# 512-column products in the plain blocks, row factors through DRAM in the last three, five weight sums a step later

**Trace summary.** The page is one execution under the profiler, slowest core; times in us unless marked ns, Lnnn a source line. Parts: engine busy times, 40 slices in busy tenths (PEclk is TensorE's granted clock), DMA queues, the critical chain, the costliest instruction groups (busy, mean ns, idle before and its releaser), DMA issues.

```text
span 757.4 us, 15715 instructions
## 1 busy us (share of the span) xinstructions
PE 737.0 (97%) x6218; PEld 610.5 (81%) x6218; DVE 546.7 (72%) x1066; ACT 345.7 (46%) x674; POOL 98.9 (13%) x137
## 2 busy tenths in 40 slices
PE   3999999999999999999999999999999999999998
PEld 2888889888578887888778887788878887688864
DVE  5467777888788775878667775777758776377747
ACT  5789756443254432553235442444325342233425
POOL 2211376763413000000000000000000000000000
PEclk9999999999999999999999999999999999999999
DMA  9877673756645444343533434343443333453302
GB/s 324 285 259 241 189 264 123 229 178 223 200 135 183 153 153 148 116 140 99 183 117 116 130 116 163 108 152 122 125 160 103 98 98 117 128 170 98 103 29 84
DMA packets 43929, 116.63 MB, mean 154 GB/s; under 512 B 4944, under 2 KB 5200, under 8 KB 42704
## 3 DMA queue, kind: packets, MB, share of 16 engines
q1 hardware_dynamic: 43856, 115.63, 47.6%
HBM read 98.83 MB, written 16.78 MB: 153 GB/s over the span
## 4 chain that ended last, share of the span: by engine, by line
PE 86%; DVE 5%; ACT 3%; issue 3%; DMA 1%; POOL 0%; SPq 0%; DVEq 0%; ACTq 0%
PE ps_v L525 16%; PE ps_v L526 15%; PE ps_v L527 15%; PE ps_y L626 12%; PE ps_g L526 8%; PE ps_g L525 8%; PE ps_g L527 8%; PE ps_v L690 1%; DMA sums<-in_up_t_dram 1%; DMA h<-in_x_rows_dram 1%; ACT g L733 1%; ACT w_hi L776 1%; DVE h L1053 0%; PE ps_m L609 0%; DVE xt L1004 0%
## 5 line engine op out<-in xcount | busy, mean ns | idle before, releaser
L525 PE MATMUL ps_v<-x_hi,w_hi 128*128 128x256 f16 x1216 | 332.0, 273 | 3.3 <-DVE ps_g L1036 1.3
L527 PE MATMUL ps_v<-x_hi,w_lo 128*128 128x256 f16 x1216 | 331.9, 273 | 0.0
L526 PE MATMUL ps_v<-x_lo,w_hi 128*128 128x256 f16 x1216 | 331.9, 273 | 0.0
L526 PE MATMUL ps_g<-x_lo,w_hi 128*128 128x256 f16 x640 | 174.8, 273 | 0.0
L527 PE MATMUL ps_g<-x_hi,w_lo 128*128 128x256 f16 x640 | 174.8, 273 | 0.0
L525 PE MATMUL ps_g<-x_hi,w_hi 128*128 128x256 f16 x640 | 174.8, 273 | 0.0
L715 ACT COPY ps_g<-ps_v 128x256 f32<-128x256 f32 x96 | 34.3, 357 | 230.7 <-PE ps_v L527 230.7
L525 PEld LDWEIGHTS ps_v<-x_hi,w_hi 128*128 128x128 f16 x1216 | 119.1, 98 | 21.4 <-DVE ps_g L1036 2.7
L526 PEld LDWEIGHTS ps_v<-x_lo,w_hi 128*128 128x128 f16 x1216 | 119.1, 98 | 15.7
L527 PEld LDWEIGHTS ps_v<-x_hi,w_lo 128*128 128x128 f16 x1216 | 119.1, 98 | 13.9
L726 ACT ACTIVATE g<-ps_g,w_unscale 128x512 f32<-128x512 f32 x128 | 87.3, 682 | 68.1 <-PE ps_g L527 68.0
(11 more groups left out here) (113 smaller groups left out, 581.7 us busy)
## 6 DMA issues: line engine op xcount, KB each, us to landing
w_lo<-w_lo_dram SPq DMA_DIRECT2D x96, 448.0 KB, 3.3
q<-in_up_t_dram SPq DMA_DIRECT2D x16, 512.0 KB, 5.1
xt<-in_x_cols_dram SPq DMA_DIRECT2D x8, 1024.0 KB, 5.2
res<-in_x_rows_dram SPq DMA_DIRECT2D x26, 256.0 KB, 3.6
out_dram<-res SPq DMA_DIRECT2D x26, 256.0 KB, 2.9
sums<-in_up_t_dram SPq DMA_DIRECT2D x12, 512.0 KB, 4.7
xs<-in_x_rows_dram SPq DMA_DIRECT2D x22, 256.0 KB, 3.8
w_lo_dram<-w_lo SPq DMA_DIRECT2D x16, 256.0 KB, 4.8
```

Of the source, the lines that this page charges most:

```text
L525: pe.matmul(to, w_hi[:, wh:wh + P], hi, start=start and kt == 0, stop=False, skip_group_check=True)
L526: pe.matmul(to, w_hi[:, wh:wh + P], lo, start=False, stop=False, skip_group_check=True)
L527: last = pe.matmul(to, w_lo[:, wl:wl + P], hi, start=False, stop=(kt == 1), skip_group_check=True)
```

**Old kernel.**

- time, median of 3: 760.05 us (759.47 to 760.5)
- profiled execution, its own time: 759.19 us
- its span: 757.4 us
- TensorE busy: 737.0 us (97%), granted clock 0.999
- VectorE busy: 546.7 us (72%)
- ScalarE busy: 345.7 us (46%)
- GpSimd busy: 98.9 us (13%)
- chain that ended last: TensorE 86%, VectorE 5%, ScalarE 3%, issue 3%
- landing of a 256 KB output store / x row load (median): 2.9 / 3.8 us

**Computes.**

```python
scale = cond @ norm_w.T + 1.0
ms = jnp.mean(x * x, axis=-1, keepdims=True)
h = x * (scale[:, None, :] * jax.lax.rsqrt(ms + EPS))
u = h @ up_w.T
val, gate = jnp.split(u, 2, axis=-1)
h = val * jax.nn.gelu(gate, approximate=False)
hq = act_quant(h)            # 127 / max|h| of the row, round, back
y = hq @ weight_quant(down_w).T   # ternary, scale mean|w|
return y + x
```

**Change tried.**

- In the plain blocks (steps 1 to 31; step 0 keeps the halves) two half-products with the same weights become one matmul of 512 columns. The x parts of these blocks are laid out so that the two halves are next to each other.
- For blocks 5, 6 and 7 the row factors are stored to DRAM, loaded back broadcast to all partitions, and put in order by a ScalarE copy. TensorE makes no transposes of them; the norms read SBUF. The waits on the norms ahead of ps_m's next use end with block 4.
- Weight sums 11 to 15 are handled in steps 34, 35, 37, 38 and 40 instead of 33, 34, 36, 37 and 39.
- The reduction of the down weights' sums (d_sum) moves from the end of VectorE's step 10 to its start.

```diff
-    SUM_AT = (20, 21, 22, 23, 24, 25, 26, 27, 28, 30, 31, 33, 34, 36, 37, 39)
+    SUM_AT = (20, 21, 22, 23, 24, 25, 26, 27, 28, 30, 31, 34, 35, 37, 38, 40)
+    RS_DRAM = 5
...
-        def x_at(c, k):
-            return ((c % 2) * NOP + (XT1 if k == XB12 else k)) * 2 * HB
+        def x_part(parts, c, k):
+            if c < 2:
+                at = (c % 2) * XO + (0 if k in (XB11, XB12) else 2) * TB
+                half = 0 if k in (XB11, XB21) else HB
+                return parts[:, at:at + 2 * TB].rearrange("p (a n) -> p a n", a=2)[:, :, half:half + HB]
+            at = ((c % 2) * NOP + k) * 2 * HB
+            return parts[:, at:at + 2 * HB].rearrange("p (a n) -> p a n", a=2)
...
+                if c > RS_DRAM and i < 2:
+                    sp.wait_ge(xn_ready, c * KT)
...
+            def store_rs(c):
+                sp.wait_ge(rs_ready, c + 1)
+                sp.dma_start(rs_dram[c].rearrange("(p i) -> p i", p=P), rs[:]).then_inc(rs_stored, 16)
+
+            def load_rs(c):
+                sp.wait_ge(rs_stored, 16 * (c - RS_DRAM + 1))
+                sp.dma_start(xs[:, 0, :], rs_dram[c].unsqueeze(0).to_broadcast([P, P * TT])).then_inc(rs_loaded, 16)
...
+                for c in range(RS_DRAM, NB):
+                    if n == rsqrt_at(c) + 2:
+                        store_rs(c)
+                    if n == rsqrt_at(c) + 3:
+                        load_rs(c)
...
+            def plain(n, op, xops, bank, start=False):
...
+                for kt in range(2):
+                    wh = wb(j) + (op * 2 + kt) * P
+                    wl = (n % LS) * WL + PAD + (op * 2 + kt) * P
+                    xa = (b % 2) * XO + (kt + (0 if XB11 in xops else 2)) * TB
+                    hi, lo = x_hi[:, xa:xa + TB], x_lo[:, xa:xa + TB]
+                    pe.matmul(bank, w_hi[:, wh:wh + P], hi, start=start and kt == 0, stop=False)
+                    pe.matmul(bank, w_hi[:, wh:wh + P], lo, start=False, stop=False)
+                    last = pe.matmul(bank, w_lo[:, wl:wl + P], hi, start=False, stop=not start and kt == 1)
                 return last
...
-                product(n, OA21, XB11, ps_v[:, n % NV, :], 0, start=True)
                 if n >= 1:
-                    product(n, OA21, XB12, ps_v[:, n % NV, :], 1)
+                    plain(n, OA21, (XB11, XB12), ps_v[:, n % NV, :], start=True)
                 if n >= NG:
                     pe.wait_ge(g_ready, n - NG + 1)
-                product(n, OA11, XB11, ps_g[:, n % NG, :], 0, start=True)
-                if n == 0:
+                if n >= 1:
+                    plain(n, OA11, (XB11, XB12), ps_g[:, n % NG, :], start=True)
...
             def direct_second(n):
+                if n >= 1:
+                    plain(n, OA12, (XB21, XB22), ps_g[:, n % NG, :]).then_inc(gate_ready, 1)
+                    plain(n, OA22, (XB21, XB22), ps_v[:, n % NV, :]).then_inc(val_ready, 1)
...
             def turn_max(b):
                 pe.wait_ge(h_max_ready, (b + 1) * J)
-                pe.wait_ge(xn_ready, min(b + 3, NB) * KT)
+                pe.wait_ge(xn_ready, min(b + 3, RS_DRAM) * KT)
...
-                for c in range(1, NB):
+                for c in range(1, RS_DRAM):
                     if n == spread_rs_at(c):
                         spread_rs(c)
...
+            def order_rs(c):
+                act.wait_ge(rs_loaded, 16 * (c - RS_DRAM + 1))
+                act.copy(xs[:, 1, :].rearrange("p (i q) -> p i q", i=TT),
+                         xs[:, 0, :].rearrange("p (q i) -> p i q", i=TT)).then_inc(rs_rows, 1)
...
+                for c in range(RS_DRAM, NB):
+                    if n == rsqrt_at(c) + 4:
+                        order_rs(c)
...
-                dve.scalar_tensor_tensor(out=xt[:, kt, :], in0=xt[:, kt, :], scalar=cs[:, at:at + 1], in1=ps_m[:],
+                rows = ps_m[:] if c < RS_DRAM else xs[:, 1, :]
+                dve.scalar_tensor_tensor(out=xt[:, kt, :], in0=xt[:, kt, :], scalar=cs[:, at:at + 1], in1=rows,
                                          op0=ALU.mult, op1=ALU.mult).then_inc(xn_ready, 1)
...
                     row_scales(b - 1)
+                if n == D_AT:
+                    dve.wait_ge(d_summed, ND)
+                    dve.tensor_reduce(d_sum[:], d_sums[:], AX.X, ALU.add).then_inc(d_sum_ready, 1)
...
-                if n == D_AT:
-                    dve.wait_ge(d_summed, ND)
-                    dve.tensor_reduce(d_sum[:], d_sums[:], AX.X, ALU.add).then_inc(d_sum_ready, 1)
```

More of the change, by code:

```diff
@@ L133, in sem @@
             return ctx.enter_context(nc.semaphore(name))
+        rs_dram = nc.dram_tensor("rs_dram", [NB, P * TT], F32, kind="Internal").ap()
         lo_dram = nc.dram_tensor("w_lo_dram", [J, P, WL], FP16, kind="Internal").ap()
@@ L203, in bass_cond_norm_geglu_bitlinear @@
         peak_top = sb("peak_top", [P, 2], BF16)
-        ident_top = x_lo[:, XT2 * 2 * HB:XT2 * 2 * HB + P].bitcast(BF16)
+        ident_top = x_lo[:, XB21 * 2 * HB:XB21 * 2 * HB + P].bitcast(BF16)
         ps_v = ctx.enter_context(nc.psum_tensor("ps_v", [P, NV, TB], F32))
@@ L257, in bass_cond_norm_geglu_bitlinear @@
         rs_rows = sem("rs_rows")
+        rs_stored = sem("rs_stored")
+        rs_loaded = sem("rs_loaded")
         xn_ready = sem("xn_ready")
@@ L522, in product @@
                     wl = (n % LS) * WL + PAD + (op * 2 + kt) * P
-                    xa = x_at(b, xop) + kt * HB
-                    hi, lo = x_hi[:, xa:xa + HB], x_lo[:, xa:xa + HB]
+                    hi, lo = x_part(x_hi, b, xop)[:, kt, :], x_part(x_lo, b, xop)[:, kt, :]
                     pe.matmul(to, w_hi[:, wh:wh + P], hi, start=start and kt == 0, stop=False, skip_group_check=True)
@@ L527, in product @@
                     last = pe.matmul(to, w_lo[:, wl:wl + P], hi, start=False, stop=(kt == 1), skip_group_check=True)
+                return last
+            def plain(n, op, xops, bank, start=False):
+                b, j = divmod(n, J)
+                for xop in xops:
+                    if (b, xop) not in met:
+                        met.add((b, xop))
+                        pe.wait_ge(x_hi_ready, made_at(b, xop))
+                        pe.wait_ge(x_lo_ready, made_at(b, xop))
+                for kt in range(2):
[6 more added lines that the diff above has]
+                    last = pe.matmul(bank, w_lo[:, wl:wl + P], hi, start=False, stop=not start and kt == 1)
                 return last
@@ L537, in direct_first @@
                     pe.wait_ge(h_ready, n - NV + 1)
-                product(n, OA21, XB11, ps_v[:, n % NV, :], 0, start=True)
                 if n >= 1:
-                    product(n, OA21, XB12, ps_v[:, n % NV, :], 1)
+                    plain(n, OA21, (XB11, XB12), ps_v[:, n % NV, :], start=True)
                 if n >= NG:
                     pe.wait_ge(g_ready, n - NG + 1)
-                product(n, OA11, XB11, ps_g[:, n % NG, :], 0, start=True)
-                if n == 0:
+                if n >= 1:
+                    plain(n, OA11, (XB11, XB12), ps_g[:, n % NG, :], start=True)
+                else:
+                    product(n, OA21, XB11, ps_v[:, n % NV, :], 0, start=True)
+                    product(n, OA11, XB11, ps_g[:, n % NG, :], 0, start=True)
                     product(n, OA21, XB12, ps_v[:, n % NV, :], 1)
-                product(n, OA11, XB12, ps_g[:, n % NG, :], 1)
+                    product(n, OA11, XB12, ps_g[:, n % NG, :], 1)
             def direct_second(n):
-                product(n, OA12, XB21, ps_g[:, n % NG, :], 0)
-                if n == 0:
+                if n >= 1:
+                    plain(n, OA12, (XB21, XB22), ps_g[:, n % NG, :]).then_inc(gate_ready, 1)
+                    plain(n, OA22, (XB21, XB22), ps_v[:, n % NV, :]).then_inc(val_ready, 1)
+                else:
+                    product(n, OA12, XB21, ps_g[:, n % NG, :], 0)
                     product(n, OA22, XB21, ps_v[:, n % NV, :], 0)
[L552 to L555, removed]
+                    product(n, OA12, XB22, ps_g[:, n % NG, :], 1).then_inc(gate_ready, 1)
+                    product(n, OA22, XB22, ps_v[:, n % NV, :], 1).then_inc(val_ready, 1)
             def first_pair(n):
@@ L762, in high @@
                     act.wait_ge(val_ready, (c - 1) * J)
-                at = x_at(c, k)
-                act.copy(x_hi[:, at:at + 2 * HB].rearrange("p (a n) -> p a n", a=2), operand(k)).then_inc(x_hi_ready, 1)
+                act.copy(x_part(x_hi, c, k), operand(k)).then_inc(x_hi_ready, 1)
             def weight_bound(j):
@@ L901, in low_first @@
             def low_first(k):
-                at = x_at(0, k)
                 pool.wait_ge(x_hi_ready, made_at(0, k))
                 pool.wait_ge(x_lo_ready, made_at(0, k) - 1)
-                pool.tensor_tensor(x_lo[:, at:at + 2 * HB].rearrange("p (a n) -> p a n", a=2), operand(k),
-                                   x_hi[:, at:at + 2 * HB].rearrange("p (a n) -> p a n", a=2),
+                pool.tensor_tensor(x_part(x_lo, 0, k), operand(k), x_part(x_hi, 0, k),
```

(3 more changed lines are left out.)

**Estimate beforehand.** TensorE was taken to bound the kernel, busy 97% of the span with 86% of the chain of waits. Wide products 2.2 + gaps 1.8 + row factors 1.3 = 5.3 us, 760.05 - 5.3 = 754.7 us, range 753.0 to 757.5.

**After the run.** The edit hardly moved the run time (-0.22%).

| | before | changed kernel |
|---|---|---|
| median of 13 executions each | 760.05 us (759.10 to 761.12) | 758.65 us (756.62 to 759.26) |
| ratio, 95% interval | | 0.9978 (0.9970 to 0.9987) |
| profiled execution, time / span | 759.19 / 757.4 us | 757.83 / 756.0 us |

The changed kernel is faster by 0.22%. Taken from the ratio that is 1.7 us (1.0 to 2.3); the two medians lie 1.4 us apart. 5.3 us were forecast. Executions of one of these two kernels lie up to 2.6 us apart.

A forecast was written before the change was run, and what follows sets the result against it.

The forecast's parts named there:

- last term: Row factors of three blocks: three sets of four transposes, 0.44 us each, leave TensorE; claimed 1.3 us.
- the premise of the sum: Whole kernel: almost nothing is waited for while a block runs, so savings in TensorE's queue or its few gaps pay.
- Wide products: Steps 1 to 31: 744 pairs of 256-column matmuls become 512-column ones, about 3.3 ns saved each, about 2.2 us.
- The sum moved from step 33 to 34: Step 33: norms go ahead, releasing the row maxima's transposes 1.3 us behind; with d_sum 2.0 us, 1.8 taken.
- The d_sum wait: TensorE's 0.7 us wait for d_sum goes, since its reduction is now first on VectorE in its step.
- Row factors: Three sets of transposes leave TensorE, 1.3 us; store and load land in 6.7 us, ScalarE copies about 0.65, no new wait.
- the loss that it allowed for: Store, load and their wait delay weight loads or norms some 3 us in each of three blocks: 763.7 us; slower 0.04.

**Why the prediction was wrong in its sum, and right in its last term.**

The time fell by 1.7 us (ratio 0.9978, interval 0.9970 to 0.9987) where 5.3 us were forecast. The step that failed is the premise of the sum: that almost nothing is waited for while a block runs, so that a change pays by what it takes out of TensorE's own queue or out of its gaps. The main cause: in the first 48 steps TensorE, though busy nearly all the time, is not the only engine that sets the pace. VectorE, ScalarE, GpSimd and the loads of the weight sums run so close behind it that what it saves there is taken up by waits for them. In the profile it was 2.35 us ahead at the transposes of the row scales in step 34, and not ahead at all in step 48 (287.44 us in both kernels). Only the row factors' 1.33 us, saved in steps 64, 80 and 96, where no new wait came behind them, reached the end.

**Wide products, forecast 2.2 us: the price was right, the step from price to time failed.** The starts of 512-column matmuls lie 215.8 ns apart and those of 256 columns 109.2 ns; 744 pairs save 744 x 2.6 ns = 1.9 us of TensorE's time, and its busy time did fall. The Trainium skill (TensorE: Matmul & The Clock Gate, "Wait — 56ns, not 53.3ns?") states a fixed cost of about 2.5 ns for each matmul on top of its columns at full clock; by that rule, as an estimate, one for two saves 2.5 ns, and the trace agrees with its 2.6 ns. But the kernel before with the 512-column products alone ran at a ratio of 1.0002 (0.9993 to 1.0011), and the whole change without them at 0.9973 (0.9962 to 0.9984), no slower than with them. One place where the gain goes can be read from VectorE's timeline in step 28 of the changed kernel. It works without a break through a weight sum's low part and the rsqrt of block 3's row factors, and only then makes the h that frees a bank of ps_v:

```profile
171.64 1.28 DVE L1018 SCALAR_TENSOR_TENSOR xs<-sums,w_scale,w_hi 128x1024 f16<-128x1024 f32 x1
172.84 0.69 DVE L1031 TENSOR_SCALAR ms<-sumsq 128x4 f32<-128x4 f32 x1
...
176.78 0.16 DVE L1045 SCALAR_TENSOR_TENSOR rs<-rs_t,rs 128x4 f32<-128x4 f32 x1
176.90 0.75 DVE L1105 SCALAR_TENSOR_TENSOR h<-ps_v,w_unscale,g 128x512 f32<-128x512 f32 x1
```

TensorE's next product starts behind it:

```profile
177.79 0.38 PE L570 MATMUL ps_v<-x_hi,w_hi 128*128 128x512 f16 x1 [0.32 <-DVE h L1105]
```

The chain of twelve small operations takes 4.1 us (172.84 to 176.90). TensorE stands here 0.3 us. In one profiled execution each of the five kernels with 512-column products it stood 0.3 to 1.3 us at this place; in the three with 256 columns, the kernel before among them, no such wait is listed. More goes in steps 34 to 48: with the wide products in the change these gave back 2.35 us, without them 0.89 us. One part of that is the load of a weight sum, told in the next paragraph.

**The sum moved from step 33 to 34, forecast as most of the 1.3 us gap: the gap closed, and the steps behind it took the time back.** The norms did go ahead and the 1.3 us ahead of the row maxima's transposes went to nothing. But with the five sums back in their old steps, and all else the same, the ratio was 0.9984 (0.9974 to 0.9993) against 0.9978, so the move is worth nothing that shows. The sum of the forecast had counted the gap that the move closes and not the steps into which the work was moved. The stretch from the GELU of step 34 to that of step 40 took 29.6 us in both profiles with 256 columns and the old steps, and 30.5 us with 256 columns and the new ones; with 512 columns it took 30.4 and 31.3 us with the old steps, 31.5 and 32.0 us with the new (one execution of each kernel). So the move costs roughly 1 us there, and the wide products cost roughly as much again.

The dearest place in it is step 37. The sum handled there has its load issued in step 36, right behind a weight load and a store, and it must land and pass through four GpSimd operations, 3.3 us from the start of the first to the end of the last. The issue of the three on the DMA queue (SPq), and GpSimd's first operation on the sum, changed kernel:

```profile
220.64 0.59 SPq L399 DMA_DIRECT2D w_lo<-w_lo_dram  x1
221.28 0.45 SPq L384 DMA_DIRECT2D w_lo_dram<-xs  x1
221.77 0.43 SPq L379 DMA_DIRECT2D sums<-in_up_t_dram  x1
...
229.04 0.73 POOL L927 TENSOR_TENSOR sums<-sums 128x256 f32<-128x256 f32 x1 [16.67 <-DMA sums<-in_up_t_dram]
```

The load took 7.2 us; ScalarE stood 2.94 us for the sum with the copies that TensorE needs behind it in its queue, and TensorE idled 0.86 and 1.58 us where it had idled 0.86 us before. The place was not new. In the kernel before, another sum stood in step 37, its load landed after 5.5 us, and ScalarE stood for it too:

```profile
233.19 1.15 ACT L782 ACTIVATE w_hi<-sums,w_scale 128x1024 f16<-128x1024 f32 x1 [1.72 <-POOL sums L878]
```

In the three profiles with 256 columns this load landed after 5.2 to 5.5 us and ScalarE stood 1.2 to 1.7 us, with the old steps as with the new; in the four with 512 columns and the same step for the load it landed after 6.1 to 7.2 us and ScalarE stood 2.1 to 2.9 us. So this longer wait goes with the wide products and not with the move of the sums. Why the load lands later there is not shown, and the other waits of steps 34 to 48, which differ from execution to execution, are not told apart. With the loads of the five moved sums one step earlier, and all else the same, the wait was gone and the kernel took 756.76 us, ratio 0.9958 (0.9947 to 0.9970). The early loads are thus worth about 1.5 us (0.9978 - 0.9958 = 0.0020), part of which may be there for the kernel before as well; no run tried that.

**The d_sum wait, forecast 0.7 us: it went, and came back as others.** At the start of its step VectorE's reduction waits for ScalarE's last sum of the down weights, with the whole weight chain behind it (timeline, VectorE, changed kernel: the row maxima's update, the d_sum reduction, and the first operation of the weight scale behind it):

```profile
70.23 0.69 DVE L1118 TENSOR_TENSOR h_max<-g,h_max 128x512 f32<-128x512 f32 x1 [0.79 <-ACT g L781]
72.92 0.16 DVE L1200 TENSOR_REDUCE d_sum<-d_sums 128x1 f32<-128x8 f32 x1 [2.00 <-ACT res L841]
73.00 0.28 DVE L996 TENSOR_REDUCE peak_all<-ps_y 128x1 f32<-128x128 f32 x1
```

VectorE stands 2.00 us, the next GELU comes 1.0 us later than before, and the peaks of the next weights reach TensorE late:

```profile
76.42 0.23 PE L639 MATMUL ps_y<-x_lo,peak_top 128*128 128x128 bf16 x1 [0.17 <-POOL peak_top L939]
...
87.80 0.23 PE L639 MATMUL ps_y<-x_lo,peak_top 128*128 128x128 bf16 x1 [0.61 <-POOL peak_top L939]
```

0.68 us of idle time went, 0.78 us came. With the reduction back at its old place TensorE stood 0.92 us for d_sum, the two waits for GpSimd were gone, and the ratio was 0.9984 (0.9974 to 0.9993) against 0.9978. The times can't tell a gain of some tenths of a microsecond from none; it is the waits in the profiles that show the exchange.

**Row factors, forecast 1.3 us: right in size and in its reason.** Three sets of transposes took 0.44 us each out of TensorE's queue. The store landed in 3.0 us and the load in 4.0 us, 7.0 together against 6.7 in the forecast, in time for the copy, and no engine that TensorE waits for was held up. The three ScalarE copies took 1.12 us each where 0.65 were put down; TensorE got no new wait from it. All six kernels with this part of the change gained 1.3 us between step 48 and the last GELU, the one without it 0.00. Alone it measured 0.9991 (0.9982 to 1.0000), 0.7 us; the 1.33 us of the trace lie at the edge of that interval.

The range of the forecast, 753.0 to 757.5 us, was too narrow on the slow side for the same reason as the sum: each term was taken to reach the end whole, and the loss that it allowed for was one of the DMA queue in the last blocks, which did not come.

**What to carry to other kernels.**

A bottleneck engine at 100% of a stage, with almost no idle time, can still have another engine right behind it; before a saving on it is counted, look at how long the engines that free its banks and feed its small transposes themselves stand idle in that stage. Here the saving reached the end only in the stages where no such wait came up. When work moves a step later, price the step that it moves into and everything that is placed relative to it, the load above all; look at the same place in the profile before, as a wait blamed on the move may already stand there; and before a wait is moved to the head of an in-order queue, see what stands behind it.

**What the runs showed of the hardware.**

TensorE ran its first products at half pace, and for how long differed between executions. In the changed kernel (timeline, TensorE) the starts lie 213 ns apart up to 20.07 us and then 109:

```profile
15.64 0.37 PE L552 MATMUL ps_v<-x_hi,w_hi 128*128 128x256 f16 x1 [0.33 <-DVE x_lo L1083]
...
19.86 0.42 PE L554 MATMUL ps_g<-x_hi,w_lo 128*128 128x256 f16 x1
20.07 0.32 PE L552 MATMUL ps_g<-x_hi,w_hi 128*128 128x256 f16 x1
...
20.33 0.27 PE L554 MATMUL ps_g<-x_hi,w_lo 128*128 128x256 f16 x1
20.44 0.27 PE L552 MATMUL ps_g<-x_hi,w_hi 128*128 128x256 f16 x1
```

256 columns in 213 ns is 1.2 GHz, in 109 ns the 2.4 GHz level with a small fixed part; the page's granted clock reads 1.00 there all the same. Ahead of this stretch TensorE had done a few small transposes and stood idle for 2.8 us. Full pace began at 19.2 us before and, in the seven other traces, anywhere from 18.5 to 21.5 us, though the products began at 15.6 to 16.2 us in all. At the third weight peak's transpose, around 23 us, TensorE stood 0.40 us ahead to 1.26 us behind the kernel before in these traces, and most of that is this stretch. The Trainium skill (TensorE: Matmul & The Clock Gate, "What's actually happening") says that the point of this transition varies from run to run of one kernel, and the eight traces, one each of kernels that differ little up to there, agree. The changed kernel's profiled execution began its products 0.25 us earlier than that of before and stood 0.34 us behind it at 23 us, so the longer stretch at half pace cost it about 0.6 us. It may make up part of the spread between executions. A difference of half a microsecond between two profiled executions of this kernel tells little unless it is read between two instructions that both have.
